# Decoder layer on one core: the causal mask moves from TensorE to VectorE, the first norm's scaling to GpSimd, and the router's small steps are merged

## The diff under test

The mask becomes a [128, 128] f32 tile, and the mask matmul goes. For each unit VectorE runs four operations, one per head, that add the mask to the PSUM scores, negate, write the result to SBUF and reduce it to the negated maximum; ScalarE then takes the exponentials from SBUF. TensorE's scores now wait for VectorE's operation of the unit two before, no longer for ScalarE's exponentials. The scaling of the first norm (`x1`) goes from VectorE to GpSimd, whose order changes: rotation work first, then the norm of both batches, and the context split behind the second rotation. Router operations that ran per batch now run once for both.

```diff
-                pe.matmul(bank[t % 2][:], ident_bf[:], mask[:].rearrange("p h k -> p (h k)"), start=True, stop=False)
...
-                need(pe, probs_ready, u - 1)
+                need(pe, max_ready, u - 1)
...
-                need(act, probsT_done, u - 3)
                 need(act, max_ready, u + 1)
                 for h in range(HU):
-                    last = act.activation(probs_a[:, t, h], bank[t % 2][:, h * T:(h + 1) * T], ACT.Exp,
+                    last = act.activation(probs_a[:, t, h], probs_a[:, t, h], ACT.Exp, scale=-1.0,
                                           bias=nmax[:, UNITS * j + t, h:h + 1])
...
+                need(dve, probsT_done, u - 3)
                 need(dve, scores_ready, u + 1)
-                dve.tensor_reduce(out=nmax[:, UNITS * j + t], in_=bank[t % 2][:].rearrange("p (h k) -> p h k", h=HU),
-                                  axis=AX_X, op=ALU.max, negate=True).then_inc(max_ready, 1)
+                hold_dve(dve, 1 + UNITS * j + t)
+                last = None
+                for h in range(HU):
+                    last = dve.tensor_tensor_reduce(probs_a[:, t, h], bank[t % 2][:, h * T:(h + 1) * T], mask[:], -1.0, -2.0 * MASKED,
+                                                    ALU.add, ALU.min, nmax[:, UNITS * j + t, h:h + 1])
+                last.then_inc(max_ready, 1)
...
# GpSimd, norm1_root; norm1 of VectorE is removed, norm1_stats(i - 1, 0) goes from step 0 to step 1
+                need(pool, kept, g)
+                need(pool, x1T_done, g)
+                need(pool, rstd1_made, n + 1)
+                hold_pool(pool, 1 + j)
+                pool.tensor_scalar(x1[:, j], pre1[:, j], mv1[:, j, 0:1], rstd1[:, j], ALU.subtract, ALU.mult).then_inc(x1_ready, 1)
...
# GpSimd, body
-                norm1_root(i - 1, 0)
                 rope_products_of(i + 1, 0)
                 rope_sums(i + 1, 0)
                 split_x(i + 1, 1)
-                split_context(i - 1)
-                gate_ends(i - 2, 0)
+                norm1_root(i - 1, 0)
                 norm1_root(i - 1, 1)
                 rope_products_of(i + 1, 1)
                 rope_sums(i + 1, 1)
+                split_context(i - 1)
+                gate_ends(i - 2, 0)
                 gate_ends(i - 2, 1)
...
# VectorE, router: once for both batches
+                dve.tensor_tensor(lg[:], bank[5][:, D:D + G * E].rearrange("p (j e) -> p j e", j=G), br[:].unsqueeze(1).to_broadcast(both),
+                                  ALU.add).then_inc(lg_step, 1)
+                dve.tensor_reduce(out=lmax[:], in_=lg[:], axis=AX_X, op=ALU.max, negate=True).then_inc(lmax_ready, 1)
...
+                dve.reciprocal(lrec[:], lsum[:]).then_inc(lrec_ready, 1)
+                dve.tensor_tensor(row[:, :, D:ROW], lexp[:], lrec[:].to_broadcast(both), ALU.mult)
+                dve.tensor_tensor(probs[:, bass.ts(g, G), :], lexp[:], lrec[:].to_broadcast(both), ALU.mult).then_inc(row_ready, 1)
```

More of the change, by code:

```diff
@@ L106, in decoder_attention @@
         ident = sb("ident", [P, P])
-        ident_bf = sb("ident_bf", [P, P], BF16)
-        mask = sb("mask", [P, HU, T], BF16)
+        mask = sb("mask", [P, T])
         minus_half = sb("minus_half", [P, 1])
         eps_col = sb("eps_col", [P, 1])
-        pool_pad = sb("pool_pad", [1, 1])
-        dve_pad = sb("dve_pad", [1, 1])
+        pool_pad = sb("pool_pad", [1, 1 + G])
+        dve_pad = sb("dve_pad", [1, 1 + G * UNITS])
         xT_raw = sb("xT_raw", [P, DC, GT])
@@ L216, in decoder_attention @@
         pool1 = sem("pool1")
-        rstd1_ready = sem("rstd1_ready")
+        rstd1_made = sem("rstd1_made")
         x1_ready = sem("x1_ready")
@@ L270, in decoder_attention, with hold_dve, hold_pool @@
         lgT_stored = sem("lgT_stored")
[L272 to L278, removed]
+        def hold_dve(dve, place=0):
+            dve.memset(dve_pad[:, place:place + 1], 0.0)
+        def hold_pool(pool, place=0):
+            pool.tensor_tensor(pool_pad[:, place:place + 1], eps_col[0:1, :], eps_col[0:1, :], ALU.add)
         block = ctx.enter_context(nc.Block())
@@ L284, in decoder_attention @@
         LATER_LOADS = ((bo[:], "bo"), (bxv[:, :, 0:D], "bxv"), (bg[:], "bg"), (nw[:], "nw"), (br[:], "br"), (bx[:], "bx"), (wr[:], "wr"))
-        N_FIXED = 10
+        N_FIXED = 9
         FIRST_PARTS = 2
@@ L396, in body @@
                         n = G * (i - 3) + j
-                        need(sp, row_ready, n + 1)
+                        need(sp, row_ready, i - 2)
                         sp.dma_start(rows_dram[:, bass.ts(n, 1), :], row[:, j:j + 1, :]).then_inc(row_stored[j], 16)
@@ L414, in _ @@
             pool.memset(ident[:], 0.0).then_inc(pool_step, 1)
-            pool.memset(ident_bf[:], 0.0).then_inc(pool_step, 1)
             pool.memset(mask[:], 0.0).then_inc(pool_step, 1)
             pool.memset(v_aug[:], 0.0).then_inc(pool_step, 1)
-            pool.wait_ge(pool_step, 4)
-            for t in (ident, ident_bf):
+            pool.wait_ge(pool_step, 3)
+            for t in (ident,):
                 pool.affine_select(out=t[:], in_=t[:], compare_op=ALU.not_equal, fill=1.0, base=0,
@@ L423, in _ @@
             pool.affine_select(out=mask[:], in_=mask[:], compare_op=ALU.is_ge, fill=MASKED, base=0,
-                               pattern=[[0, HU], [-1, T]], channel_multiplier=1).then_inc(consts, 1)
+                               pattern=[[-1, T]], channel_multiplier=1).then_inc(consts, 1)
             pool.memset(v_aug[:, :, :, HD:HD + 1], 1.0).then_inc(consts, 1)
@@ L505, in norm1_root @@
                 need(pool, pool1, n + 1)
-                pool.tensor_tensor(rstd1[:, j], rstd1[:, j], minus_half[:], ALU.pow).then_inc(rstd1_ready, 1)
+                pool.tensor_tensor(rstd1[:, j], rstd1[:, j], minus_half[:], ALU.pow).then_inc(rstd1_made, 1)
+                need(pool, kept, g)
[3 more added lines that the diff above has]
+                pool.tensor_scalar(x1[:, j], pre1[:, j], mv1[:, j, 0:1], rstd1[:, j], ALU.subtract, ALU.mult).then_inc(x1_ready, 1)
             def norm2_roots(g):
@@ L602, in transpose_qk @@
                     need(pe, v_ready, G * g)
-                    need(pe, lg_step, G * (g - 3))
+                    need(pe, lg_step, g - 3)
                 else:
@@ L626, in scores @@
                     last = pe.matmul(bank[t % 2][:, k * 2 * T:(k + 1) * 2 * T], qstack[:, j, tile, :],
-                                     kstack[:, j, :, tile, :], start=False, stop=(k == 1))
+                                     kstack[:, j, :, tile, :], start=True, stop=True)
                 last.then_inc(scores_ready, 1)
@@ L853, in router_T @@
                     return
-                need(pe, lg_step, G * (g + 1))
+                need(pe, lg_step, g + 1)
                 if exists(g + 4):
@@ L1066, in router_exponentials @@
                 n = G * g + j
-                need(act, row_ready, n - 1)
-                need(act, lmax_ready, n + 1)
+                need(act, row_ready, g)
+                need(act, lmax_ready, g + 1)
                 act.activation(lexp[:, j], lg[:, j], ACT.Exp, bias=lmax[:, j], accum_out=lsum[:, j]).then_inc(lexp_ready, 1)
@@ L1207, in norm1_stats @@
                 dve.bn_stats(stats[:, 0], pre1[:, j]).then_inc(stats1, 1)
-                need(dve, rstd1_ready, n - 1)
+                need(dve, x1_ready, n - 1)
                 need(dve, stats1, n + 1)
@@ L1211, in norm1_stats @@
                 dve.bn_aggr(mv1[:, j], stats[:, 0]).then_inc(var1_ready, 1)
[L1213 to L1221, removed]
             def x1T_low(g):
@@ L1322, in rms_norm, with router_maximum, router_probs @@
                 dve.scalar_tensor_tensor(row[:, j, 0:D], x2[:, j], rrms2[:, j], nw[:], ALU.mult, ALU.mult).then_inc(xn_ready, 1)
-            def router_maximum(g, j):
+            def router_maximum(g):
                 if not exists(g):
                     return
-                n = G * g + j
-                need(dve, lexp_ready, n - 1)
+                both = [P, G, E]
+                need(dve, lexp_ready, G * g)
                 need(dve, lgT_done, g)
                 need(dve, lg_done, G * (g + 1))
[L1331 to L1335, removed]
+                dve.tensor_tensor(lg[:], bank[5][:, D:D + G * E].rearrange("p (j e) -> p j e", j=G), br[:].unsqueeze(1).to_broadcast(both),
+                                  ALU.add).then_inc(lg_step, 1)
+                need(dve, lg_step, g + 1)
+                dve.tensor_reduce(out=lmax[:], in_=lg[:], axis=AX_X, op=ALU.max, negate=True).then_inc(lmax_ready, 1)
+            def router_probs(g):
                 if not exists(g):
                     return
[L1338 to L1343, removed]
+                both = [P, G, E]
+                need(dve, lexp_ready, G * (g + 1))
+                dve.reciprocal(lrec[:], lsum[:]).then_inc(lrec_ready, 1)
+                need(dve, lrec_ready, g + 1)
+                dve.tensor_tensor(row[:, :, D:ROW], lexp[:], lrec[:].to_broadcast(both), ALU.mult)
```

(11 more changed lines are left out.)

## What the kernel has to compute

```python
# 64 batches of 128 tokens, D = 256, 16 heads of 16; ctx_1024 has the same shape as x
scores = einsum('bhtd,bhsd->bhts', rope(q), rope(k))
mask = where(tril(ones((t, t))), 0.0, -inf)
probs = softmax((scores + mask) / sqrt(dh), axis=-1)
x = layernorm(x + (probs @ v) @ W_o.T + b_o)         # self attention, first norm
x = layernorm(x + gated_cross_attention(x, ctx_1024))
logits = rms_norm(x) @ router_weight.T + router_bias # 16 experts
probs = softmax(logits)
# each expert takes its 512 best tokens, runs 256 -> 1024 -> 256 with gelu,
# outputs are weighed by the gates and added; a last layernorm follows
```

## Baseline

| | us |
|---|---|
| median of 3 runs | 1819.66 (1816.43 to 1822.83) |
| profiled execution, its own time | 1816.95 |
| its span in the profile | 1814.9 |
| busy in the span: PE / DVE / ACT / POOL | 1554.8 / 1416.1 / 956.0 / 1072.0 |
| exponentials, 128x128 each (ACT) | 297.7, 400 ns each |
| score matmuls, 128x256 each (PE) | 151.2, 377 ns each |
| rotation products, 128x512 (POOL) | 1.28 each, two per batch |
| rotation sums, 128x256 (POOL) | 0.73 each, two per batch |
| context split, cast and subtract (POOL) | 0.60 and 1.27, once per pass |

### Profiler output for the unedited kernel

The page is one execution under the profiler, slowest core; times in us unless marked ns, Lnnn a source line. Parts: engine busy times, 40 slices in busy tenths (PEclk is TensorE's granted clock), DMA queues, the critical chain, the costliest instruction groups (busy, mean ns, idle before and its releaser), DMA issues. The chain is left out here.

```text
span 1814.9 us, 42582 instructions
## 1 busy us (share of the span) xinstructions
PE 1554.8 (86%) x12826; PEld 1390.8 (77%) x12826; DVE 1416.1 (78%) x3454; ACT 956.0 (53%) x2609; POOL 1072.0 (59%) x1467
## 2 busy tenths in 40 slices
PE   5899999999999999999999999634469989999950
PEld 4888988888888888888888888533458878778840
DVE  4578888888888888888888887568758777877835
ACT  2567666666665766666666666300334434433417
POOL 4556656756666665675666663300078888888733
PEclk8899999999999999999999999978779999999975
DMA  5334443443433334343343342010045444454428
GB/s 183 115 103 114 118 120 108 117 120 95 129 114 104 119 117 113 108 117 123 95 131 112 100 119 73 31 31 0 7 158 136 124 133 120 115 139 112 111 45 349
DMA packets 152994, 203.22 MB, mean 112 GB/s; under 512 B 27937, under 2 KB 130209, under 8 KB 147185
## 3 DMA queue, kind: packets, MB, share of 16 engines
q1 hardware_dynamic: 136880, 176.88, 31.3%
q0 software_dynamic: 14336, 17.35, 5.6%
q10 hardware_dynamic: 1728, 8.39, 1.1%
HBM read 134.28 MB, written 68.26 MB: 112 GB/s over the span
## 5 line engine op out<-in xcount | busy, mean ns | idle before, releaser
L937 ACT ACTIVATE probs_a<-bank,nmax 128x128 f32<-128x128 f32 x1024 | 297.7, 400 | 14.4 <-DVE nmax L1167 11.5
L1932 PE MATMUL cbank<-xeT,w 128*128 128x512 f32 x768 | 194.7, 411 | 33.4 <-ACT h_full L1986 27.9
L1986 ACT ACTIVATE h_full<-cbank,b 128x512 f32<-128x512 f32 x128 | 88.0, 688 | 236.3 <-PE cbank L1932 176.7
L1932 PEld LDWEIGHTS cbank<-xeT,w 128*128 128x128 f32 x768 | 148.6, 197 | 74.6 <-ACT h_full L1986 34.5
L1949 PE MATMUL cbank<-w,h 128*128 128x256 f32 x1536 | 183.0, 279 | 0.6 <-DVE h L2030 0.6
L1949 PEld LDWEIGHTS cbank<-w,h 128*128 128x128 f32 x1536 | 179.8, 188 | 1.9 <-DVE h L2030 1.0
L1167 DVE TENSOR_REDUCE nmax<-bank 128x4 f32<-128x512 f32 x256 | 174.6, 682 | 7.3 <-PE bank L626 5.8
L641 PE MATMUL bank<-ident,probs_a 128*128 128x128 f32 x1024 | 154.5, 274 | 0.8 <-ACT probs_T L947 0.7
L626 PE MATMUL bank<-kstack,qstack 128*128 128x256 f32 x512 | 151.2, 377 | 0.0
L641 PEld LDWEIGHTS bank<-ident,probs_a 128*128 128x128 f32 x1024 | 123.0, 142 | 13.6 <-ACT probs_T L947 1.2
L1884 POOL DMA_INDIRECT x_rows<-y,scatter_rows x64 | 106.7, 1667 | 18.2 <-issue 18.2
(11 more groups left out here) (258 smaller groups left out, 4431.4 us busy)
## 6 DMA issues: line engine op xcount, KB each, us to landing
qk_halves<-qkT SPq DMA_DIRECT2D x64, 512.0 KB, 2.8
w_raw<-in_w SPq DMA_DIRECT2D x32, 1024.0 KB
qstack<-qk_halves SPq DMA_DIRECT2D x192, 128.0 KB, 2.9
kstack<-qk_halves SPq DMA_DIRECT2D x384, 64.0 KB, 2.9
normed_rows<-row SPq DMA_DIRECT2D x64, 136.0 KB, 1.9
xT_raw<-in_xT SPq DMA_DIRECT2D x64, 128.0 KB, 2.4
xb<-in_x SPq DMA_DIRECT2D x32, 256.0 KB, 2.7
cT_raw<-in_cT SPq DMA_DIRECT2D x32, 256.0 KB, 3.3
```

The source lines that it names most:

```text
L937: last = act.activation(probs_a[:, t, h], bank[t % 2][:, h * T:(h + 1) * T], ACT.Exp, bias=nmax[:, UNITS * j + t, h:h + 1])
L1932: last = pe.matmul(bank[m % 2][:], w1[:, k, a, c, m * P:(m + 1) * P], xeT[:, b, c, :], start=(s == 0 and c == 0), stop=(s == 2 and c == DC ...
L1986: act.activation(h_full[:, m % 2], bank[m % 2][:], ACT.Gelu, bias=b1[:, k, m:m + 1]).then_inc(gelu_ready, 1)
```

## Forecast, written ahead of the run

TensorE was to bound a pass at 32.8 us, VectorE close by at about 33 with waits; with a context wait, 33.7 us a pass, 1.1 less, over 32 passes 35 us: 1784 us, range 1752 to 1835.

## Timing with the edit

Run time went up by 2.4%.

The changed kernel takes 1863.08 us (median of 4 runs, 1861.99 to 1865.33) against 1821.24 us for the kernel before beside it. The ratio is 1.0235, with a 95% interval of 1.0214 to 1.0255: slower by 42 us, where 35 us less had been forecast.

A forecast was written before the change was run, and what follows sets the result against it.

The forecast's parts named there:

- TensorE sets the pace: Steady pass of 34.8 us: TensorE, busy 33.92 us, bounds it; losing eight mask matmuls saves 2.0 us a pass.
- the 31.5 forecast: VectorE's need per pass after the change, about 31.5 us, with waits about 33.
- Waits of the scores for ScalarE: TensorE's scores in each pass: they stop waiting for ScalarE; no separate size given.
- the 0.25 forecast: TensorE's throughput gain per removed mask matmul, 0.25 us, eight a pass.
- VectorE's price: Masking on VectorE: four operations of 0.30 us and a memset, 1.26 us for 0.68, 4.6 us a pass more.
- the way to a slower kernel: New VectorE operation costs 0.40 us, a pass 36 us, about 1850 us in all; slower had 0.27.
- a second bound just below TensorE: VectorE per pass, about 33 us with waits, just below TensorE's 32.8 us as the forecast words it.
- GpSimd's order: Context split behind second rotation: context at about 532.1, just where TensorE uses it; a wait takes part of the gain.
- GpSimd's room: GpSimd gets about 2 us more a pass and has room for it.
- Merging: Router steps on VectorE, merged for both batches, give back about 1.5 us a pass.

## Looking back

### Why the prediction was wrong

The kernel became 42 us slower, 1863 against 1821 us, where 1784 was forecast with a range up to 1835 and 0.63 on faster.

**The main cause.** TensorE did get the shorter work that was forecast, and then stood waiting for longer than it had gained. After the change it waits 1.87 us in each pass for the context, which GpSimd splits last, and before the change it did not wait for it at all. A pass grew from 34.81 to 36.37 us. In stretch Y (from the transposition of the normed rows to that of `x1`), where most of the mask matmuls stood, it fell from 19.5 to 18.8 us. In stretch X, the rest, it rose from 15.3 to 16.7 us, and in two passes of three to 18.0 us, because TensorE's clock fell after the wait. By pass that is -0.7 for Y, +1.5 for X and +0.8 for the clock, which makes the 1.6 measured. With the context split alone moved up, the part of the clock, 20 us of the 42, went away. The rest did not: TensorE then waited for the gate sums (`gate_ends` on GpSimd, then VectorE) and the projections instead.

**"TensorE sets the pace."** This is the step that failed: VectorE with its waits and TensorE with its work were put at about 33 us a pass, and the pass at 33.7. It came from an average, TensorE busy for 33.92 us of 34.8. TensorE's busy time came out as forecast, 32.79 us against 32.8, but its idle time in a pass at full clock rose from 1.0 to 2.7 us. VectorE's busy time was 30.7 us, below the 31.5 forecast, so the sum of neither engine sets the pass; the waits between them do. Before the change TensorE already waited 0.5 us a pass for VectorE's projections, and that in X. (Waits of the scores for ScalarE, which the forecast also took off, stood nowhere among its waits.) With no causal mask on any engine, and GpSimd's context split and gate sums moved up, X still took 15.40 us against 15.28 before: in that order less work on TensorE did not shorten it. Removing the mask matmuls shortened two steps that have no waits, from one unit's transposition to the next one's, by 0.22 us each (3.83 to 3.62 and 5.32 to 5.09 us), near the 0.25 forecast, but what this earned became waiting. With the mask back on TensorE and the rest of the change kept, the wait for the context was 1.1 us in place of 1.87 and Y 19.45 us in place of 18.80.

**VectorE's price.** The forecast was 1.26 us a unit in place of 0.68, and a new operation of 0.40 us was named as the way to a slower kernel. Four operations took 0.93 us: 0.21 us apart and one last read. The price was lower than forecast and the kernel slower all the same, so it was luck that this way to the other side, 36 us a pass, came so near the 36.4 measured; 36 us over 32 passes would also give 1858 us and not the 1850 written there. With the mask part alone on the old kernel VectorE was busy for 32.4 us of 35.4 and the time was 1841 us; TensorE waited 1.2 us a pass for the projections and 1.1 for the rotation, before 0.5 and 0.4. The forecast had VectorE as a second bound just below TensorE; it did slow the kernel, but by delivering late, with time of its own to spare.

**GpSimd's order.** The forecast saw that the context split, put behind the second rotation, would come late, and let it take part of the gain. It came 7.6 us after the rotation's input instead of 6.1, since the norm of `x1`, with its scaling of 1.21 us, held the rotation up by 1.6 us. TensorE waited 1.87 us for it, more than the 1.0 us a pass by which its busy time fell. With the mask back on TensorE and the rest of the change kept, the kernel took 1841 us with a wait of 1.1 us.

**What the forecast left out: the clock.** After the 1.87 us wait the granted clock read 0.5, the lower level of 1.2 GHz, for about 3.5 us in two passes of three. The forecast has no term for it. With the split alone moved up, the wait and the slow stretches were gone and the time was 1843 us: 20 us, half of the loss. It was the clock alone that this gave back. X took 16.79 us there and 16.71 in the passes of the changed kernel that kept full clock, because TensorE waited 0.8 us for the gate sums, still behind the rotation, and 1.3 us in place of 0.4 for the projections. The Trainium skill, "TensorE: Matmul & The Clock Gate", section "Part 1: The HAM clock gate", says that the throttled state is the default and activity lifts it; the trace agrees as far as a standstill of TensorE of 1.85 us or more ends less than 2 us before each of the 19 falls between 100 and 1100 us.

**GpSimd's room.** The forecast said that GpSimd has room. It has time (24.7 us busy in 35.5), but its work holds VectorE up. Of the merged router steps, the scaling into the output row (128x32) lasted 1.74 us, against 0.63 for the two before, and ended with GpSimd's product (510.88 and 510.83 us). Merging was to give back about 1.5 us a pass; the router operations took 2.6 us before and 2.4 after. With both of GpSimd's late jobs (context split and gate sums) moved up, that operation lasted 3.3 us, TensorE waited 1.4 us a pass for what stood behind it, and the kernel stayed at 1864 us although X had shrunk to 15.8. Two one-tensor operations in its place lasted 3.4 us together (1859 us). The Trainium skill, "SBUF — State Buffer", section "Who interferes with whom", says that a VectorE instruction with two SBUF inputs contends with a GpSimd instruction that reads SBUF, and that forms with one SBUF input can too in a two-port mode; both forms were held up here. That the ports are what held them up no run isolates.

**What stays open.** How the 1.5 us of X divide between gate sums and mask operations holds for the orders that were run only: moving both GpSimd jobs up took 0.95 us off X, leaving the mask out another 0.4. No run tells the scaling's move to GpSimd, GpSimd's new order and the merged router steps apart; together, without the masking, they cost 22 us. Why the clock fell after two waits of three and not after the third, which was as long, is open too. That an order exists in which masking on VectorE pays was neither shown nor excluded; none of the four experiments that kept that masking was as fast as before.

### What to carry to other kernels

Cut the period of a pipeline at the places where one engine hands over to another, and ask in each piece who waits for whom. An engine that is 97% busy on average need not set the length of every piece, and work taken from it can turn into waiting. Before moving a job to an engine with spare time, look at what stands behind it in that engine's queue and at what the other engines do at that moment: room in the sum says nothing of either. A new standstill of TensorE can cost more than itself: the one of 1.87 us here brought the clock down, those of 1.1 to 1.6 us in the steady passes did not.

### What the runs showed of the hardware

- A VectorE operation with an accumulated minimum, 128x128 from PSUM and SBUF to SBUF, is recorded as 286 ns and a read of 82 ns, but the next starts after 0.21 us: four cost about 0.93 us.
- GpSimd's scaling of 128x256 by two per-row values takes 1214 ns, steady from 1213 to 1242; VectorE's took 402 to 1344 ns before, with a median of 740 over the whole trace and a mean of 927 from 300 to 996 us.
- TensorE's clock fell in two passes of three after waits of 1.87 us, and in none of the steady passes (100 to 1100 us) with waits of up to 1.6 us. In the trace with the mask part alone one fall came later, at 1122 us, where the pipeline runs out, behind two waits of 1.2 and 0.5 us less than a microsecond apart.
- A VectorE operation from SBUF to SBUF on 16 or 32 elements a row, 0.2 us where nothing ran beside it, lasted 1.3 to 3.8 us on average in the traces in which GpSimd's products ran beside it; the longest, 3.6 to 4.0 us, ended only behind three or four GpSimd instructions that began after it.
